# Expert weights applied before the scatter, and ScalarE work in the decaying attention

## The edit

Weights in the expert phase, sums and norms on ScalarE.

In the decaying attention ScalarE now applies the layer norm (with a shift that VectorE prepares) and copies the sums of squares out of PSUM, on a semaphore of its own that fires before the projection. In the expert phase each slot's weight is written to a DRAM tensor, one 4-byte element per token and choice, and gathered again per block by GpSimd; VectorE multiplies the output and b2 by it before the store. In the mixing phase `combine` is then one plain addition of 512 columns per choice. The routing now carries choice and token in one signed code, in two halves of `p_y`, which takes four small steps more before the rows can be drawn.

```diff
 # decaying attention: tensor
                 for t in range(TB):
                     for c in range(DC):
-                        pe.matmul(p_m[s][:, t:t + 1], osq[...], ones[:, :], ...)
+                        last = pe.matmul(p_m[s][:, t:t + 1], osq[...], ones[:, :], ...)
+                last.then_inc(summed, 1)
 # decaying attention: scalar
+            def norm(n, s):
+                act.wait_ge(shifted, n + 1)
+                for t in range(TB):
+                    last = act.activation(xn[:, s, t, :], tile_of(X, n, t), ACT.Identity, scale=rstd[:, s, t:t + 1], bias=shift[:, s, t:t + 1])
+                last.then_inc(normed, 1)
+            def read_sums(n, s):
+                act.wait_ge(summed, n + 1)
+                act.activation(sum_sq[:, s, :], p_m[s][:, 0:TB], ACT.Copy).then_inc(sum_sq_ready, 1)
             for b, h, s in far_turns(act):
                 if has_next(b):
                     squares(b + 1, 1 - s)
                 if has_next(b, 2):
                     values(b + 2, s)
+                if has_next(b, 3):
+                    norm(b + 3, 1 - s)
+                if has_next(b):
+                    read_sums(b + 1, 1 - s)
 # decaying attention: vector
-            def norm(n, s):
-                dve.wait_ge(rstd_ready, n + 1)
-                layer_norm_apply(...)
+            def centre(n, s):
+                wait_alone(dve, stood_v, (rstd_ready, n + 1))
+                dve.scalar_tensor_tensor(shift[:, s, :], aggr[:, s, :, 0], -1.0, rstd[:, s, :], ALU.mult, ALU.mult).then_inc(shifted, 1)
             def add(n, s):
                 dve.wait_ge(rms_ready, n + 1)
+                dve.wait_ge(y_ready, n + 1)
...
-                if has_next(b, 2):
-                    norm(b + 2, s)
+                if has_next(b, 3):
+                    centre(b + 3, 1 - s)
                 if has_next(b):
                     scan(b + 1, 1 - s)
-                if not (isinstance(b, int) and b == B):
-                    dve.wait_ge(y_ready, b + 1)
-                    dve.tensor_copy(sum_sq[:, s, :], p_m[s][:, 0:TB]).then_inc(sum_sq_ready, 1)
                 if has_next(b, 4):
+                    dve.wait_ge(normed, b + 3)
                     measure(b + 4, s)
 # experts: gpsimd
+            def draw_weights(j):
+                if j >= RING:
+                    pool.wait_ge(s_["gy_ready"], j - RING + 1)
+                for t in range(tiles(j)):
+                    n = first_row(j) // P + t
+                    pool.indirect_dma_start(weight[:, j % RING, t:t + 1], None, weights,
+                                            bass.IndirectOffsetOnAxis(ap=weight_i[:, n:n + 1], axis=0)).then_inc(weighed[j % RING], 16)
             for j in range(NG):
...
+                if j == RING - 1:
+                    pool.wait_ge(s_["places_ready"], 1)
+                    pool.wait_ge(s_["loaded_back"], 16)
+                    for i in range(RING):
+                        draw_weights(i)
+                elif j >= RING:
+                    draw_weights(j)
 # experts: scalar, in the loop over the groups, after the Gelus of a group
+                if isinstance(j, int) and j == 0:
+                    act.wait_ge(s_["weights_ready"], 1)
+                    with nc.allow_non_contiguous_dma(reason="one weight per token and choice"):
+                        act.dma_start(weights.rearrange("(k t p) a -> p (k t a)", k=2, p=P), wt[:, :, :].rearrange("p k t -> p (k t)")).then_inc(s_["loaded_back"], 16)
 # experts: vector
-            dve.tensor_scalar(source_i[:, :], p_y[:, 0:NBLK], float(MID), None, ALU.add).then_inc(s_["source_ready"], 1)
+            step(dve.tensor_copy(codes[:, :, :], p_y[:, 0:2 * NBLK].rearrange("p (k n) -> p k n", k=2)))
+            step(dve.tensor_tensor(code[:, :], codes[:, 0, :], codes[:, 1, :], ALU.add))
+            step(dve.tensor_scalar(code_up[:, :], code[:, :], 0.0, -1.0, ALU.is_gt, ALU.mult))
+            step(dve.scalar_tensor_tensor(source[:, :], code[:, :], float(MID), code_up[:, :], ALU.add, ALU.add))
+            dve.tensor_copy(source_i[:, :], source[:, :]).then_inc(s_["source_ready"], 1)
+            step(dve.tensor_scalar(code_up[:, :], codes[:, 1, :], 0.0, float(B * S), ALU.not_equal, ALU.mult))
+            dve.tensor_tensor(weight_i[:, :], source[:, :], code_up[:, :], ALU.add).then_inc(s_["places_ready"], 1)
...
+                dve.wait_ge(weighed[r], drawn_by(j, r, i))
+                for t in range(tiles(j)):
+                    last = dve.tensor_scalar(b2_w[:, r % 2, t, :], b2[...], weight[:, r, t:t + 1], None, ALU.mult)
+                last.then_inc(s_["bias_ready"], 1)
+                dve.wait_ge(s_["bias_ready"], j + 1)
                 dve.wait_ge(s_["y_ready"], j + 1)
...
-                    last = dve.tensor_tensor(gy[:, r % 2, t, :], p_y[:, t * D:(t + 1) * D], b2[...], ALU.add)
+                    last = dve.scalar_tensor_tensor(gy[:, r % 2, t, :], p_y[:, t * D:(t + 1) * D], weight[:, r, t:t + 1], b2_w[:, r % 2, t, :], ALU.mult, ALU.add)
 # mixing: vector, combine
                 for k in range(2):
-                    for t in range(TB):
-                        last = dve.scalar_tensor_tensor(tile_of(X, n, t), got[:, s, k, t, :], wt[:, k, bass.ds(TB * n + t, 1)],
-                                                        tile_of(X, n, t), ALU.mult, ALU.add)
-                        chain.done(last)
+                    chain.done(dve.tensor_tensor(X[:, bass.ds(TB * n, TB), :], X[:, bass.ds(TB * n, TB), :], got[:, s, k, :, :], ALU.add))
                     chain.wait()
```

More of the change, by code:

```diff
@@ L217, in decay_attention @@
         rstd = ph.sb("rstd", [P, 2, TB])
+        shift = ph.sb("shift", [P, 2, TB])
         v = ph.sb("v", [P, 2, DC, S])
@@ L234, in decay_attention @@
         measured, rstd_ready = ph.sem("measured"), ph.sem("rstd_ready")
+        summed, shifted = ph.sem("summed"), ph.sem("shifted")
         var_eps, mean_eps = ph.sem("var_eps"), ph.sem("mean_eps")
         sum_sq_ready, rms_ready = ph.sem("sum_sq_ready"), ph.sem("rms_ready")
-        stood_p = ph.sem("stood_p")
+        stood_p, stood_v = ph.sem("stood_p"), ph.sem("stood_v")
         chain_v, chain_a = ph.sem("chain_v"), ph.sem("chain_a")
@@ L303, in project @@
                     for c in range(DC):
-                        pe.matmul(p_m[s][:, t:t + 1], osq[:, s, c, t * P:(t + 1) * P], ones[:, :],
-                                  start=(c == 0), stop=(c == DC - 1))
+                        last = pe.matmul(p_m[s][:, t:t + 1], osq[:, s, c, t * P:(t + 1) * P], ones[:, :],
+                                         start=(c == 0), stop=(c == DC - 1))
+                last.then_inc(summed, 1)
                 for t in range(TB):
@@ L343, in squares @@
                 act.activation(osq[:, s, :, :], o[:, s, :, :], ACT.Square).then_inc(squared, 1)
+            def norm(n, s):
[6 more added lines that the diff above has]
+                act.activation(sum_sq[:, s, :], p_m[s][:, 0:TB], ACT.Copy).then_inc(sum_sq_ready, 1)
+            norm(0, 0)
+            norm(1, 1)
             values(0, 0)
@@ L347, in _ @@
             squares(0, 0)
+            norm(2, 0)
+            read_sums(0, 0)
             for b, h, s in far_turns(act):
@@ L370, in measure @@
                 layer_norm_stats(dve, chain, lambda t: tile_of(X, n, t), stats[:, s, :, :], aggr[:, s, :, :], measured)
-            def norm(n, s):
-                dve.wait_ge(rstd_ready, n + 1)
-                layer_norm_apply(dve, lambda t: tile_of(X, n, t), lambda t: xn[:, s, t, :], aggr[:, s, :, :], rstd[:, s, :], normed)
+            def centre(n, s):
+                wait_alone(dve, stood_v, (rstd_ready, n + 1))
+                dve.scalar_tensor_tensor(shift[:, s, :], aggr[:, s, :, 0], -1.0, rstd[:, s, :], ALU.mult, ALU.mult).then_inc(shifted, 1)
             def scan(n, s):
@@ L392, in _ @@
             measure(1, 1)
-            norm(0, 0)
-            norm(1, 1)
+            centre(0, 0)
+            centre(1, 1)
+            dve.wait_ge(normed, 1)
             measure(2, 0)
+            dve.wait_ge(normed, 2)
             measure(3, 1)
+            centre(2, 0)
             scan(0, 0)
@@ L1522, in experts_ffn @@
     tokens = nc.dram_tensor("moe_tokens", (B * S, D), F32, kind="Internal").ap()
+    weights = nc.dram_tensor("moe_weights", (2 * B * S, 1), F32, kind="Internal").ap()
     with Phase(nc, "moe") as ph:
@@ L1570, in experts_ffn @@
         place = ph.sb("place", [P, 2, NT])
+        token_up = ph.sb("token_up", [P, NT])
+        codes = ph.sb("codes", [P, 2, NBLK])
+        code = ph.sb("code", [P, NBLK])
+        code_up = ph.sb("code_up", [P, NBLK])
+        source = ph.sb("source", [P, NBLK])
+        weight_i = ph.sb("weight_i", [P, NBLK], U32)
+        weight = ph.sb("weight", [P, RING, 2])
+        b2_w = ph.sb("b2_w", [P, 2, 2, D])
         blk = ph.sb("blk", [P, 2, NT])
@@ L1594, in experts_ffn @@
```

(25 more changed lines are left out.)

## The program it belongs to

```python
# sublayer 1: decaying attention (after a layer norm of x)
S = lam * S + k v_t ;  o_t = q S                   # scan over the tokens
o = o * rsqrt(mean(o * o) + 1e-6) * norm_weight
x = x + o @ o_w.T

# sublayer 3: experts (xt = layer norm of x)
probs = softmax(xt @ gate_w.T)
top_w, top_i = top_k(probs, 2);  top_w = top_w / (sum(top_w) + 1e-9)
out_all = gelu(xt @ w1 + b1) @ w2 + b2             # 8 experts
x = x + sum(out_all[top_i] * top_w)                # two rows per token

# sublayer 4: time and channel mixing, reads that x
```

## Where the time went without the edit

| | |
|---|---|
| median of 3 runs | 1962.32 us (1961.99 to 1964.51) |
| the profiled execution: its own time, and its span | 1964.35 us, 1962.2 us |
| mean granted clock of TensorE | 0.956 |
| PE, DVE, ACT, POOL busy over the span | 87%, 62%, 57%, 31% |
| decaying attention, us 20 to 100 (end holds the next phase's start): PE, DVE busy | 54.87, 57.81 of 80 |
| experts, us 560 to 620: PE, DVE busy | 60.00, 6.48 of 60 |
| mixing, us 1130 to 1450: PE, DVE, ACT, POOL busy | 295.46, 291.20, 197.67, 198.04 of 320 |

### Profiler output for the unedited kernel

The page is one execution under the profiler, slowest core; times in us unless marked ns, Lnnn a source line. Parts: engine busy times, 40 slices in busy tenths (PEclk is TensorE's granted clock), DMA queues, the critical chain, the costliest instruction groups (busy, mean ns, idle before and its releaser), DMA issues. The chain is left out here.

```text
span 1962.2 us, 40701 instructions
## 1 busy us (share of the span) xinstructions
PE 1700.4 (87%) x13407; PEld 1390.9 (71%) x13412; DVE 1223.2 (62%) x4212; ACT 1116.5 (57%) x2552; POOL 616.6 (31%) x783
## 2 busy tenths in 40 slices
PE   6677777779999999999988999999995999999963
PEld 5455555557788888889976877777774777777742
DVE  6689999957311111110107899899964988888756
ACT  2289999932222222222326666566643888888855
POOL 3333232321211111100114666666632122222217
PEclk9889999979999999999999999999997999999985
DMA  3100100025855565647955000000002111111002
GB/s 118 47 26 18 26 24 20 2 76 186 265 184 192 172 199 164 205 160 236 324 173 172 22 22 22 19 15 22 22 1 66 41 34 34 34 34 34 2 1 86
DMA packets 111695, 171.96 MB, mean 88 GB/s; under 512 B 6832, under 2 KB 86576, under 8 KB 110864
## 3 DMA queue, kind: packets, MB, share of 16 engines
q1 hardware_dynamic: 95248, 142.55, 22.1%
q0 software_dynamic: 6480, 17.70, 3.1%
q10 hardware_dynamic: 9776, 9.31, 1.4%
HBM read 143.45 MB, written 26.08 MB: 86 GB/s over the span
## 5 line engine op out<-in xcount | busy, mean ns | idle before, releaser
L1886 ACT ACTIVATE moe_hT<-moe_p_h,lane_a 128x256 f32<-128x256 f32 (+1 forms) x344 | 131.5, 434 | 370.8 <-PE moe_p_h L1828 370.8
L1828 PE MATMUL moe_p_h<-moe_gT,moe_w 128*128 128x256 f32 (+1 forms) x1376 | 255.7, 344 | 0.8 <-issue 0.8
L1838 PE MATMUL moe_p_y<-moe_w,moe_hT 128*128 128x256 f32 x1136 | 252.3, 379 | 0.0
L1828 PEld LDWEIGHTS moe_p_h<-moe_gT,moe_w 128*128 128x128 f32 x1376 | 227.3, 192 | 25.4 <-issue 1.0
L1336 ACT ACTIVATE xb_pr<-xb_sc,xb_nmax 128x256 f32<-128x256 f32 x512 | 221.1, 501 | 38.8 <-DVE xb_nmax L1393 38.7
L1838 PEld LDWEIGHTS moe_p_y<-moe_w,moe_hT 128*128 128x128 f32 x1136 | 212.5, 190 | 27.1
L1393 DVE CUSTOM_DVE_ANT_0 xb_sc<-xb_p_s,xb_neg 128x256 f32<-128x256 f32 x512 | 187.1, 419 | 54.1 <-PE xb_p_s L1202 52.6
L837 ACT ACTIVATE xa_pr<-xa_sc,xa_nmax 128x256 f32<-128x256 f32 (+1 forms) x512 | 204.1, 453 | 17.5 <-DVE xa_nmax L917 17.1
L1718 POOL DMA_INDIRECT moe_gx<-moe_tokens,moe_source_i x71 | 67.5, 951 | 456.0 <-PE moe_p_t L1815 400.1
L2031 DVE TENSOR_TENSOR moe_gy<-moe_p_y,lane_a 128x256 f32<-128x256 f32 x71 | 27.5, 421 | 229.0 <-PE moe_p_y L1838 229.0
L2006 DVE COPY moe_gT<-moe_p_t 128x512 f32<-128x512 f32 (+1 forms) x43 | 25.7, 599 | 231.9 <-PE moe_p_t L1815 231.9
(11 more groups left out here) (343 smaller groups left out, 3436.0 us busy)
## 6 DMA issues: line engine op xcount, KB each, us to landing
moe_w<-in_L_ffn_w_dram SPq DMA_DIRECT2D x86, 1024.0 KB
moe_rows_out<-moe_gy ACTq DMA_DIRECT2D x28, 256.0 KB
xb_kv<-moe_w SPq DMA_DIRECT2D x18, 256.0 KB, 2.1
X<-in_x_dram SPq DMA_DIRECT2D x4, 1024.0 KB, 9.8
xa_ctx<-in_ctx_turned_dram SPq DMA_DIRECT2D x16, 256.0 KB, 3.1
moe_tokens<-moe_XN_s SPq DMA_DIRECT2D x16, 256.0 KB, 2.2
xb_k_in<-xb_kv SPq DMA_DIRECT2D x16, 256.0 KB
xb_v_in<-xb_kv SPq DMA_DIRECT2D x16, 256.0 KB
```

What stands on the lines that cost most here:

```text
L1828: last = pe.matmul(p_h[n % 3][:, k * width:(k + 1) * width], w1[:, r, ic, (2 * n + k) * P:(2 * n + k + 1) * P], gT[:, r % 2, ic, 0:width], ...
L1838: last = pe.matmul(p_y[:, t * D:(t + 1) * D], hT[:, hc, t * P:(t + 1) * P], w2[:, r, hc, :], start=(hc == 0), stop=(hc == HC - 1))
L1886: last = act.activation(hT[:, 2 * n + k, 0:width], p_h[n % 3][:, k * width:(k + 1) * width], ACT.Gelu, bias=b1[:, bass.ds(e * HC + 2 * n + ...
```

## Expected

Limits: a VectorE-GpSimd loop, then TensorE, in decaying attention; VectorE in mixing; TensorE in experts. Attention -4.5, mixing -6, routing +1, stall +12, clock +2 gave +4.5, so 1967 us, range 1948 to 1990.

## Timing with the edit

The kernel now needs 0.7% more time.

The changed kernel takes 1978.69 us (median of 6 runs, 1971.31 to 1981.62) where the kernel before takes 1963.41 (6 runs); the ratio is 1.007, 95% interval 1.0057 to 1.0083: 0.7% slower, clear of the noise though small. The profiled execution of the changed kernel took 1981.62 us with a span of 1979.8, against a span of 1962.2 before, so 17.6 us are to be found.

| point in the program | before, us | after, us | lead or lag of the changed kernel |
|---|---|---|---|
| last addition of the decaying attention | 83.1 | 76.2 | -6.9 |
| first projection after the routing's gate stage | 463.9 | 458.4 | -5.5 |
| first expert group's transposes | 508.29 | 503.65 | -4.6 |
| second group's output matmuls start | 533.10 | 551.45 | +18.4 |
| third group's hidden layer starts | 540.01 | 560.40 | +20.4 |

A forecast was written before the change was run, and what follows sets the result against it.

The forecast's parts named there:

- two savings: Decaying attention about 4.5 us and mixing phase about 6 us, both forecast as time saved.
- one wait in the experts: Expert phase: TensorE stalls about 12 us for the first group's output, paid once.
- a price per packet for the store: Expert phase, weights' store: 512 elements per DMA engine at 42 ns, up to 21 us; taken as 19 us with landing.
- The load of expert weights beside the store: Expert phase: weight loads share the DMA engines with the store; named without a size of its own.
- The rest of that sum: Experts: store issued near 520.4 us, output needed about 533; two draws and landing 4 us, VectorE 1.7, ending near 545.
- The 2 us of a lower clock: Expert phase, after TensorE's stall: some 2 us lost at a lowered clock, paid once.
- The decaying attention, forecast at -4.5 us: Decaying attention: the loop through VectorE and GpSimd opens, TensorE's some 3.6 us sets the turn; 0.3 us saved a turn.
- The mixing, forecast at -6 us: Mixing phase: two plain additions (1.35 us) replace four weighted (2.5 us) a turn; 0.4 us a turn counted, given the gather wait.
- The routing, forecast at +1 us: Start of the expert phase: four added routing steps delay the first rows by about 1 us.
- The strongest way to the other side: Experts: 4-byte packets at 20 ns or less hide the store behind the second hidden layer, leaving savings: 1953 us; faster 0.38.

## Afterwards

### Why the forecast of a small loss held, and the loss came out larger

The forecast was 1967 us: two savings, and one wait in the experts larger than both. The kernel came out at 1978.69 us, 15.3 above its 1963.41 before, where 4.7 above the time before was forecast. The wait is where it was forecast; the term that was mis-sized is the landing of the weights' store, and the way in which it was priced did not hold. The other misses nearly cancel, which is luck: 2.4 us more gain in the decaying attention, 2.3 less in the mixing, and 1.8 given back in the experts' gate stage. That the stated range of 1948 to 1990 held the result says little, since it also held the opposite outcome of 1953.

- *The main cause.* The changed kernel stores 8192 weights to DRAM as single 4-byte elements, and the first expert group's output can't be scaled before they have come back. The store took 30.0 us to land, and TensorE waited 21.6 us before the second group's output matmuls. With the same 32 KB stored as 128 pieces of 256 bytes, and everything else kept, the store landed in 4.8 us, TensorE did not wait, and the kernel took 1953.47 us.
- *The failed step: a price per packet for the store, "I take 19 us with landing".* The forecast read 42 ns from packets of 1 KB, made it 21 us for 512 per engine, and took 19 us with the landing, since smaller packets might be quicker. The store took 30.0 us. Its packets have no one price: in the changed kernel none moved in the first 2.9 us, 3126 in the two us from 518 (10 ns each per engine) and 4498 in the 13 us from 520 (46 ns). And the landing comes later than the packets. With the weight load behind the store held back, the last packet was through 21 us after the issue, as the 42 ns gave by chance, and the store landed 6.5 us after it; with half of the weights in 4-byte pieces, 4035 of 4256 packets had moved 7.3 us after the issue, and it landed after 17.4. So the landing went with the number of 4-byte pieces (17.4 us for 4096, 27.5 and 30.0 for 8192), and not with the pace of the first thousands of packets. The load of expert weights beside the store, named as a risk, is worth little: with it held back the kernel took 1982.4 us.
- *The rest of that sum held.* TensorE needed the output 14.4 us after the store's issue (12.6 forecast); gather and VectorE took 6.0 us after the landing (5.7 forecast); 14.4 against 36.0 leaves the 21.6. The 2 us of a lower clock came too: at the end of the wait the granted clock was 0.50, the lower level of 1.2 GHz, and the matmuls behind it took 9.11 us instead of 7.07.
- *The decaying attention, forecast at -4.5 us.* It gave -6.9 in the trace and, alone on the kernel before, 1958.11 against 1965.3 us. The turn fell from 4.06 to 3.68 us and is now filled by TensorE, as argued. (The 1.30 us for which VectorE waited on GpSimd's root is read from the last turns; in those before, where VectorE takes the next row's statistics meanwhile, the wait is 0.36 us and the turn the same 4.06.)
- *The mixing, forecast at -6 us.* From its first key projection to its last hidden layer it took 429.7 and 428.7 us with weighted additions (the kernel before, and the one with the decaying attention's part alone) and 426.0, 426.0, 428.1 and 427.9 in the four kernels with plain ones: -2.2 us on average. VectorE's additions lost 7.1 us (34.8 to 27.7), but one plain addition took 990 ns on average rather than the 674 used in the sum, and the mixing of the three time inputs beside it rose from 51.7 to 56.9 us. The swings of the additions belong to VectorE and GpSimd meeting. Of the 32 plain additions 8 took 1.60 to 1.81 us and the others 0.68 to 0.75; each of the 8 began after GpSimd's product for the gain had begun, and ended 0.55 us behind it (in the four kernels with plain additions the slow ones are 36 of 128, all so). In four turns of the changed kernel the addition began first, by less than 0.1 us; there it took 0.69 us, and the product 1.74 to 1.82 in place of 1.27. This is a turn in which the product began first (start us, us, engine, line, operation):

```profile
1271.70 1.27 POOL L2255 TENSOR_TENSOR mix_gain_v<-mix_keep,mix_vals 128x512 f32<-128x512 f32 x1
...
1271.91 2.33 DVE L2614 TENSOR_TENSOR X<-X,mix_got 128x512 f32<-128x512 f32 x2 [1.46 <-DMA mix_got<-moe_rows_out,mix_which]
```

The Trainium skill, page "SBUF — State Buffer", section "Who interferes with whom", says that a VectorE instruction with two SBUF inputs contends with a GpSimd instruction that reads SBUF, and calls what they share an exclusive lock; the trace agrees, with 1.60 us for the first of these two additions and 0.69 for the second.

- *The routing, forecast at +1 us.* The four small steps cost 1.05 us (the lead shrank from 5.5 to 4.45 us there).
- *The strongest way to the other side,* a store hidden behind the second hidden layer with a time of 1953 us, came out to the number, in part by luck: the kernel whose store is hidden took 1953.47 us, 11.8 below the kernel before beside it, where 9.5 below was forecast. In its trace the decaying attention gave 7.7 us, the mixing 3.7, and 2.1 came from a higher granted clock in the experts' gate stage, which was no term of the sum. Its condition, 20 ns per 4-byte packet or less, was not the right one: with half of the weights in 4-byte pieces most packets went at 17 ns, and TensorE still waited 12.31 us.

Not settled: what fills the 6.5 us between the last packet and the landing, why later 4-byte pieces take 44 to 46 ns where the first take 10, and whether it is their number or their place that costs. The 64 elements of a partition lie 512 bytes apart, so that pieces of neighbouring partitions fall side by side; no run has as many pieces in other places. The Trainium skill, page "DMA: Bandwidth & Descriptors", gives 512 bytes as the smallest transfer at full rate and says that below it the engine reads, modifies and writes ("Specifications"); and it says that the last descriptor waits until the data are written, which "can cause a surprisingly long delay especially when the write target is HBM" ("Anatomy of one DMA — SWDGE (gpsimd) path", a path other than this store's). The runs fit both, with 44 to 46 ns for a later piece and 6.5 us behind the last, and show neither mechanism.

### What to carry to other kernels

Count a small transfer in pieces, not in bytes: 32 KB as 8192 single elements took 30.0 us, as 128 rows 4.8 us, so a table that one core writes and gathers again should lie in memory as the writer holds it, with the permutation put into the index (an estimate from that store: the run left the index as it was, and no kernel with a new index was run). When work moves to an earlier phase, look for the first use of what it needs: here the whole loss is one wait, for the output of the first of 43 groups (43 and not 39: 28 of two blocks and 15 of one), and from the third group's hidden layer to the last the experts take 475.2 us in both kernels. A saving on a busy engine is worth what its stage gets shorter: 7.1 us less of additions shortened the mixing by about 2.2.

### What the runs showed of the hardware beyond this

A store of many tiny pieces also slows large transfers that run beside it and behind it. The fifth group's loads, issued 8 us into the store, took 21.4 and 23.5 us to land, where the median of these loads is 8.5. With half of the weights in 4-byte pieces, no such packet was left from 523.5 to 528 us, before the landing, and yet only 40 packets of loads moved, at 1.4 us each (78.3% of 16 engines for 4.5 us); packets of the same size, 4 KB, took 168 ns in us 600 to 602 of the kernel before:

```profile
q1 hardware_dynamic: 40, 0.16, 78.3%
```

The gate stage of the experts, whose TensorE and VectorE work the change leaves alone, took between 37.4 and 41.5 us, with TensorE busy almost throughout and the time going with the granted clock. Windows of that stage (us; busy us of PE, PEld, DVE, ACT, POOL; PEclk, DMA share, GB/s), in the changed kernel:

```profile
415.50:457.00 41.50, 41.50 (x244) 33.75 (x243) 23.64 (x93) 8.96 (x15) 16.45 (x43) 0.75 0.41 131
```

and in the kernel with the store in 256-byte pieces:

```profile
415.00:452.60 37.60, 37.55 (x242) 30.77 (x242) 23.65 (x93) 8.96 (x15) 16.57 (x43) 0.84 0.46 144
```

The kernel before, and the one with the decaying attention's part alone, took 39.7 us at 0.80. So the 1.8 us by which the changed kernel's lead shrank in this stage (7.3 to 5.5 us) go with the lower granted clock, 0.75, and not with the routing's longer set-up on GpSimd, which both of the windows above contain. The clock in this stage may also be one reason for the spread of several microseconds between runs of one kernel; that is not shown.
